# A two-layer language-model tower on one core: the sign weights of the MLP in one part, its phases interleaved, and two steps moved from VectorE to ScalarE and GpSimd

## The chip, the cores and the metric

The kernel runs on one core of a Trainium2 chip. A core has five engines with an instruction queue each: TensorE (PE, its weight loads shown as PEld), VectorE (DVE), ScalarE (ACT), GpSimd (POOL) and SyncE (SP, here only the issue of DMAs). The metric is the device time of one launch in microseconds, all inputs in device memory at the start and the output there at the end.

## The reference

2 x 1024 tokens pass an embedding, two attentions and two feed-forward layers, each added to the residual `h` after a layer norm. What the change touches:

```python
# layer 0 attention, 16 heads of 16
scores = jnp.einsum('bhqd,bhkd->bhqk', q, k) * hs ** (-0.5)
p = jax.nn.softplus(scores)
p = p * p
causal = jnp.tril(jnp.ones((t, t), dtype=p.dtype))
p = p * causal
attn = p / (jnp.sum(p, axis=-1, keepdims=True) + 1e-09)
...
# layer 1 feed-forward, D = 256, H = 1024
alpha = jax.lax.stop_gradient(jnp.mean(jnp.abs(w), axis=1, keepdims=True))
bw = alpha * jnp.sign(w)
return w + jax.lax.stop_gradient(bw - w)
...
h = jnp.einsum('bsd,hd->bsh', x, bw1) + b1
h = jax.nn.gelu(h, approximate=False)
out = jnp.einsum('bsh,dh->bsd', h, bw2) + b2
```

## The kernel before

The program is a row of blocks with a barrier between them: `embed_phase`, then for each of two layers `qkv_phase`, the attention, `proj_phase`, and the experts (layer 0) or the MLP (layer 1). Within a block each engine has its own hand-written order of instructions, tied to the others by semaphores; nothing schedules it. `ps` is the eight banks of PSUM.

**Embedding** (lines 159 to 328). The token rows are gathered, transposed and multiplied, `h` is written by ScalarE (L324). Meanwhile VectorE makes the MLP's weights: the mean magnitude `alpha` (L240, L242), the signs (L251, L255), then `alpha` times the sign in fp32 (L262, L265). TensorE transposes them in 32 blocks (L307), four to a bank; ScalarE copies a bank rounded to fp32r (L328, the high part), VectorE subtracts it from the bank (L272, the low part). A product of two fp32 numbers is made as three fp32r matmuls in `products` (L864): high by high, low by high, high by low.

**Projection of q, k and v** (`qkv_phase`, once in each layer). For each of two batches b there are eight units u of 128 features by 512 tokens. TensorE multiplies (six matmuls), ScalarE writes the first bf16 part of the result to `splits[:, u % 4, 0]` (L468), VectorE the remainder `rest` (L431) and its bf16 rounding (L423), the second part; GpSimd subtracts again (L454), the third part. SyncE stores the three parts to DRAM (L527) and in batch 1 also reloads them, stacked for the attention (L551). The buffer of unit u is free for ScalarE when the store of unit u - 4 has landed. VectorE's order is remainder(u), then rounding(u - 1), so that unit u is rounded only behind the remainder of u + 1.

**Softplus attention** (`softplus_attention`). Eight groups `it` of four heads and one batch, in each 18 units `s` of up to 128 keys by 1024 scores. Of a unit: TensorE makes the scores (L572, L576), VectorE caps them at 40 (L737), ScalarE takes Exp and Ln (L724, L726), VectorE takes the maximum with the score (L747), GpSimd squares (L762), and five units later TensorE multiplies with the values, which carry a column of ones, so that the sums of `p` come with it (L601). A group has two chunks `qc` of 512 queries. After the last unit of a chunk ScalarE copies the transposed result (`act_sums`, L609), TensorE turns it token-major into bank 7 two steps later (`pe_token_major`, L616), and three steps later VectorE normalises it straight from the bank (`dve_norm`: add 1e-9, L622; reciprocal, L625; multiply, L627). `turn` says in which step such a thing stands:

```python
def turn(units, step, lag, after):
    return [qc for qc in range(QC) if step == units.last_unit[units.last[qc]] + lag + after]
```

**MLP** (`mlp_phase`). After the layer norm of a batch, split in high and low parts (L373, L381), there are four chunks c of 512 tokens. `hidden(c)` makes eight units f: six matmuls of 512 columns (L864), Gelu with bias (ScalarE, L1563), its copy to fp32r (L1568) and the low part (VectorE, L1526). `output(c)` makes four token tiles t of 24 matmuls of 256 columns each, and VectorE adds each to `h` (L1535), from where it is stored (L1613). TensorE's order is hidden(0), then for each c all of hidden(c + 1) and then all of output(c); at the end output(3) alone.

## Time and profile before

| | us |
|---|---|
| runs | 1200.23, 1200.51, 1202.57 (median 1200.51) |
| the profiled execution | 1201.88, its span 1199.9 |
| embedding | 0 to 59.4 |
| projection, layer 0 | 59.4 to 120.2 |
| softplus attention | 120.2 to 489.4 |
| projection, layer 1 | 702.6 to 765.1 |
| MLP | 1090.8 to 1199.9 |

Over the span TensorE is busy for 930.4 us (78%), VectorE for 846.3 (71%), ScalarE for 650.6 (54%) and GpSimd for 479.9 (40%); the mean granted TensorE clock is 0.865. Since the blocks are parted by barriers, their lengths add up, and each is to be read by itself: what bounds one block says nothing about the next. An engine's busy share over the whole span is of little use here. Of a timeline row the first number is the start, the second the time, and the bracket says how long the engine sat idle before it and who released it; waits under 0.15 us are not shown.

### The profile page before, as it was taken

To read this page: it belongs to the slowest core of one execution; us is meant where nothing else is said; L and a number is where in the kernel's file an instruction comes from. 1 tells how busy PE (TensorE), PEld (TensorE's weight loads), DVE (VectorE), ACT (ScalarE), POOL (GpSimd) and SP (SyncE) were. 2 spreads that over 40 slices of the span, in tenths; PEclk is the share of its full clock that TensorE was granted. 3 is DMA by queue.
4 is the path that set the end of the run, shared out by engine and by line. 5 is a ranking of instruction groups with operands and counts; after the bars stand their busy time and mean duration, and the time that the engine had idled before them with its cause. 6 is when DMAs were issued, how large, how long until landed. Compare 5 with 4: busy or idle time off the path is not lost. (4 is left out here: it accounts for less than half of the span.)

```text
span 1199.9 us, 17891 instructions
## 1 busy us (share of the span) xinstructions
PE 930.4 (78%) x5667; PEld 531.9 (44%) x5667; DVE 846.3 (71%) x1507; ACT 650.6 (54%) x852; POOL 479.9 (40%) x368
## 2 busy tenths in 40 slices
PE   5877766766766666757999429779998999887999
PEld 4756222222212222644666227434444444346788
DVE  1973899999999999465777485677676776428332
ACT  2533888888888988222333133125554555665451
POOL 5033887887787787114666254600000000004000
PEclk9979587787787877866999759769998999999899
DMA  6226640230330000091222403933124330000001
GB/s 217 91 79 184 106 53 15 39 53 12 41 52 0 0 1 1 1 383 51 89 89 86 145 29 121 207 41 50 30 32 54 54 55 2 2 1 1 14 23 36
DMA packets 46313, 76.19 MB, mean 63 GB/s; under 512 B 7648, under 2 KB 28384, under 8 KB 45856
## 3 DMA queue, kind: packets, MB, share of 16 engines
q1 hardware_dynamic: 41216, 60.80, 22.4%
q0 software_dynamic: 5024, 14.42, 3.7%
q8 instruction: 45, 0.74, 0.3%
q14 instruction: 28, 0.23, 0.1%
HBM read 53.11 MB, written 21.89 MB: 63 GB/s over the span
## 5 line engine op out<-in xcount | busy, mean ns | idle before, releaser
L572 PE MATMUL ps<-stacks 96*128 96x512 bf16 (+7 forms) x768 | 226.8, 373 | 121.0 <-DVE soft_probs L747 106.0
L762 POOL TENSOR_TENSOR soft_probs<-soft_probs 128x1024 f32<-128x1024 f32 x144 | 272.6, 1893 | 73.7 <-DVE soft_probs L747 72.5
L1453 DVE TENSOR_REDUCE mx<-ps 128x1 f32<-128x512 f32 (+3 forms) x384 | 184.2, 549 | 63.8 <-PE ps L1389 55.3
L1436 ACT ACTIVATE probs<-ps 128x1024 f32<-128x1024 f32 (+2 forms) x160 | 148.2, 938 | 125.4 <-PE ps L576 94.8
L572 PEld LDWEIGHTS ps<-stacks 96*128 96x128 bf16 (+1 forms) x768 | 75.1, 107 | 260.1 <-DVE soft_probs L747 190.0
L737 DVE TENSOR_SCALAR soft<-ps 128x1024 f32<-128x1024 f32 x144 | 174.9, 1215 | 16.8 <-PE ps L576 15.1
L747 DVE TENSOR_TENSOR soft_probs<-ps,soft 128x1024 f32<-128x1024 f32 x144 | 175.7, 1220 | 4.7 <-ACT soft L726 3.9
L724 ACT ACTIVATE soft<-soft 128x1024 f32<-128x1024 f32 x144 | 152.0, 1056 | 45.5 <-DVE soft L737 40.5
L726 ACT ACTIVATE soft<-soft 128x1024 f32<-128x1024 f32 x144 | 152.2, 1057 | 4.6
L1386 PE MATMUL ps<-stacks 96*128 96x512 bf16 (+3 forms) x384 | 117.7, 359 | 17.9 <-DVE mx L1453 10.4
L601 PE MATMUL ps<-soft_probs,vg 128*32 128x512 f32 (+3 forms) x768 | 106.4, 650 | 15.7 <-ACT oT L609 10.2
L576 PE MATMUL ps<-mask_kq,identb 128*128 128x128 bf16 x512 | 109.3, 243 | 0.0
L562 POOL COPY vg<-v_attn 128x512 f32<-128x512 f32 (+1 forms) x16 | 9.6, 610 | 201.5 <-PE ps L601 201.4
L1221 PE MATMUL ps<-ew,ffn_xT 128*128 x156 | 76.1, 611 | 0.4 <-issue 0.3
L1386 PEld LDWEIGHTS ps<-stacks 96*128 96x128 bf16 x384 | 37.4, 101 | 83.8 <-DVE mx L1453 63.9
L601 PE MATMUL ps<-probs,vg 128*32 128x512 f32 (+3 forms) x768 | 71.7, 492 | 0.0
L864 PE MATMUL ps<-qkv_x,qkv_w 128*128 128x512 f32 x192 | 55.3, 441 | 13.0 <-DVE rest L431 9.6
L454 POOL TENSOR_TENSOR splits<-rest,splits 128x512 bf16<-128x512 f32 x32 | 37.6, 1179 | 64.7 <-DVE splits L423 64.7
L1151 ACT ACTIVATE ffn_xT<-ffn_xT 128x256 f32<-128x256 f32 x39 | 16.3, 418 | 80.9 <-DVE ffn_xT L1095 80.9
L1552 POOL TENSOR_TENSOR h<-h,b_sb 128x256 f32 x16 | 14.2, 925 | 113.1 <-DVE mlp_xn L356 113.1
L1389 PE MATMUL ps<-mask_qk,identb 128*128 128x128 bf16 x256 | 57.3, 234 | 0.0
L576 PEld LDWEIGHTS ps<-mask_kq,identb 128*128 128x128 bf16 x512 | 56.3, 110 | 2.0
(196 smaller groups left out, 1441.2 us busy)
## 6 DMA issues: line engine op xcount, KB each, us to landing
stacks<-qk_parts SPq DMA_DIRECT2D x192, 128.0 KB, 5.5
qk_parts<-splits SPq DMA_DIRECT2D x32, 384.0 KB, 2.8
ew<-in_expert_w SPq DMA_DIRECT2D x8, 768.0 KB, 9.5
eb<-in_expert_b SPq DMA_DIRECT2D x1, 3072.0 KB, 20.2
raw_w<-in_w SPq DMA_DIRECT2D x2, 1024.0 KB, 9.7
x_rows<-ffn_xn SPq DMA_DIRECT2D x2, 1024.0 KB, 4.8
ffn_xT<-y_rows SPq DMA_DIRECT2D x8, 256.0 KB, 5.4
ew<-y_rows SPq DMA_DIRECT2D x8, 256.0 KB, 5.6
```

Of the source, the lines that this page charges most:

```text
L572: last = nc.tensor.matmul(ps[:, first_bank + bank, col:col + cols], stack[0:rows_, 1, j, i * P:(i + 1) * P], stack[0:rows_, 0, j, q0:q0 + ...
L576: last = nc.tensor.matmul(ps[:, first_bank + bank, col:col + P], identb[:], mask_kq[:], start=False, stop=True)
L601: last = nc.tensor.matmul(ps[32 * j:32 * j + 32, bank, 512 - cols:512], vg[:, i, j, :], prob(u)[:, half, col:col + cols], start=(i == 0), ...
L724: nc.scalar.activation(x, x, ACT.Exp).then_inc(e_done, 1)
L726: nc.scalar.activation(x, x, ACT.Ln, bias=1.0).then_inc(ln_done, 1)
L737: nc.vector.tensor_scalar(units.filled(soft[:, ring(i, s)], s), sc(i, s), CAP, None, ALU.min).then_inc(cap_done, 1)
L747: nc.vector.tensor_tensor(pr, sc(i, v), x, ALU.max).then_inc(mx_done, 1)
L762: nc.gpsimd.tensor_tensor(pr, pr, pr, ALU.mult).then_inc(sq_done, 1)
L1221: last = nc.tensor.matmul(ps[:, s % 2, :], sx[:, s % 2, k, :], ew[:, bass.ds(e, 1), k * 512:(k + 1) * 512], start=(k == 0), stop=(k == KC ...
L1386: scores = nc.tensor.matmul(ps[:, bank, 0:keys], stacks[0:KR, i, 0, j, t * P:(t + 1) * P], stacks[0:KR, i, 1, j, k0:k0 + keys], start=True ...
L1436: nc.scalar.activation(units.filled(probs[:, s % NP], s), units.filled(ps[:, 2 * (s % 2):2 * (s % 2) + 2, :], s), ACT.Exp).then_inc(p_done, 1)
L1453: nc.vector.reduce_max(dst, ps[:, MAX_BANKS[w % 3], 0:keys], AX.X).then_inc(am_done, 1)
```

## The change

Four edits.

**Signs in one part.** The weights are kept as signs alone (1, 0, -1: the two comparisons are exchanged so that the sign comes out right), which one fp32r part holds exactly. The low parts, the steps L262 and L265 and VectorE's part of the transposed copies go. `alpha` of the first matrix becomes the scale of the Gelu; `alpha` of the second is spread over the partitions by two matmuls with a matrix of ones and copied by ScalarE into `alpha2`, and VectorE multiplies each output tile by it before it adds it to `h` in a second instruction. A unit takes four matmuls and an output tile 16.

**MLP interleaved.** TensorE's order is now two hidden units of c + 1, then one output tile of c; VectorE's order follows.

**Second part in `qkv_phase`.** GpSimd makes the rounding right ahead of its own subtraction; VectorE keeps only the remainder.

**Normalising the softplus chunks.** ScalarE copies bank 7 to `o_sb` (step 3 after the chunk), GpSimd adds `tiny` (step 3), VectorE takes the reciprocal (step 5), GpSimd multiplies into `attn` (its step 4, which waits for that reciprocal). TensorE may overwrite bank 7 once ScalarE has copied it. The softmax attention of layer 1 keeps `dve_norm`.

```diff
@@ embedding @@
-                        nc.vector.tensor_scalar(sg[:], w[:], 0.0, None, ALU.is_gt).then_inc(sign_done, 1)
+                        nc.vector.tensor_scalar(sg[:], w[:], 0.0, None, ALU.is_lt).then_inc(sign_done, 1)
...
-                        nc.vector.scalar_tensor_tensor(sg, sg, al, w, ALU.mult, ALU.add).then_inc(eff_done, 1)
...
-                        nc.vector.tensor_tensor(sg[:], w[:], sg[:], ALU.subtract).then_inc(eff_done, 1)
...
+                    for k in range(KC):
+                        nc.vector.tensor_scalar(alpha_diag[:, k, :], ident[:], alpha[:, HC + k:HC + k + 1], None,
+                                                ALU.mult).then_inc(diag_made, 1)
...
-                        nc.vector.tensor_tensor(w_dst(1, n), ps[:, 4 + n % 4, :], w_dst(0, n).bitcast(F32),
-                                                ALU.subtract).then_inc(wT_lo, 1)
...
+                        last = nc.tensor.matmul(ps[:, 0, k * P:(k + 1) * P], ones_f[:], alpha_diag[:, k, :],
+                                                start=True, stop=True)
...
+                    nc.scalar.activation(alpha2[:], ps[:, 0, 0:D], ACT.Copy).then_inc(alpha_row, 1)
@@ qkv_phase @@
-                        nc.vector.tensor_copy(splits[:, u % 4, 1, :], rest[:, u % 4, :]).then_inc(qk_mid, 1)
...
+                            pool.wait_ge(qk_r, 1 + NF * m + u + 1)
+                            nc.gpsimd.tensor_copy(splits[:, u % 4, 1, :], rest[:, u % 4, :]).then_inc(qk_mid, 1)
                             pool.wait_ge(qk_mid, 1 + NF * m + u + 1)
@@ softplus_attention: TensorE, ScalarE, VectorE, GpSimd @@
-            pe.wait_ge(attn_done, 1 + QC * n + qc)
+            pe.wait_ge(taken, 1 + QC * n + qc)
...
+                        for qc in turn(units, s, LAG, 3):
+                            act.wait_ge(o_ps, 1 + QC * it + qc + 1)
+
+                            act.wait_ge(attn_done, reach(QC * it + qc - 1))
+                            nc.scalar.activation(o_sb[:, qc % 2, :], ps[:, 7, :], ACT.Copy).then_inc(o_taken, 1)
...
-                        for qc in turn(units, s, LAG, 3):
-                            dve_norm(dve, 0, it, it, qc, 7, dsum, rden, attn)
+                        for qc in turn(units, s, LAG, 5):
+                            dve.wait_ge(dsum_done, 1 + QC * it + qc + 1)
+                            dve.wait_ge(attn_done, 1 + QC * it + qc)
+                            nc.vector.reciprocal(rden[:], dsum[:]).then_inc(rden_done, 1)
...
+                        for qc in turn(units, s, LAG, 3):
+                            pool.wait_ge(o_taken, 1 + QC * it + qc + 1)
+                            nc.gpsimd.tensor_tensor(dsum[:], chunk(qc)[:, :, :, HD], tiny[:],
+                                                    ALU.add).then_inc(dsum_done, 1)
                         if s < NU:
...
+                        for qc in turn(units, s, LAG, 4):
+                            pool.wait_ge(rden_done, 1 + QC * it + qc + 1)
+                            plain(pool)
+                            nc.gpsimd.tensor_tensor(
...
+                                ALU.mult).then_inc(attn_done, 1)
@@ mlp_phase @@
-                            nc.vector.tensor_tensor(h[:, w, :], h[:, w, :], ps[:, 6 + t % 2, 0:D],
-                                                    ALU.add).then_inc(mo_done, 1)
...
+                        nc.vector.tensor_tensor(scaled[:, w % 4, :], ps[:, 6 + w % 2, 0:D], alpha2[:],
+                                                ALU.mult).then_inc(mo_scaled, 1)
...
+                        nc.vector.tensor_tensor(h[:, w, :], h[:, w, :], scaled[:, w % 4, :],
+                                                ALU.add).then_inc(mo_done, 1)
...
-                                                 ACT.Gelu, bias=b1_sb[:, f:f + 1]).then_inc(hid_f, 1)
+                                                 ACT.Gelu, bias=b1_sb[:, f:f + 1],
+                                                 scale=alpha[:, f:f + 1]).then_inc(hid_f, 1)
...
+                    for c in range(NCH):
+                        for t in range(4):
+                            if c < NCH - 1:
...
+                                for f in (2 * t, 2 * t + 1):
+                                    hidden(c + 1, f)
+                            if t == 0:
+                                pe.wait_ge(hid_lo, 1 + (c + 1) * HC)
+                            output(c, t)
```

How the instructions stand in order, at the places of which the prediction speaks. TensorE at the end of the MLP, before (L864 is `products`; `w1T` the hidden units, `w2T` the output tiles):

```order
L390 MATMUL ps<-ident,mlp_xn 128x128 x16
L864 MATMUL ps<-mlp_x,w1T 128x512 x48
L390 MATMUL ps<-ident,mlp_xn 128x128 x16
L864 MATMUL ps<-mlp_x,w1T 128x512 x48
L864 MATMUL ps<-w2T,hT 128x256 x96
```

and in the changed kernel:

```order
L391 MATMUL ps<-ident,mlp_xn 128x128 x16
L1622 MATMUL ps<-mlp_x,w1T 128x512 x32
L391 MATMUL ps<-ident,mlp_xn 128x128 x16
L1622 MATMUL ps<-mlp_x,w1T 128x512 x8
L1632 MATMUL ps<-w2T,hT 128x256 x16
L1622 MATMUL ps<-mlp_x,w1T 128x512 x8
L1632 MATMUL ps<-w2T,hT 128x256 x16
```

Hidden units and output tiles now alternate, 8 and 16 matmuls at a time, for twelve such pairs; the last four output tiles stand alone.

VectorE in the first batch of `qkv_phase`, before (`rest` the remainder, `splits` the rounding):

```order
L431 SCALAR_TENSOR_TENSOR rest<-ps,splits 128x512 x2
L423 CAST splits<-rest 128x512
L431 SCALAR_TENSOR_TENSOR rest<-ps,splits 128x512
L423 CAST splits<-rest 128x512
L431 SCALAR_TENSOR_TENSOR rest<-ps,splits 128x512
```

and GpSimd there in the changed kernel:

```order
L448 CAST splits<-rest 128x512
L450 TENSOR_TENSOR splits<-rest,splits 128x512
L448 CAST splits<-rest 128x512
L450 TENSOR_TENSOR splits<-rest,splits 128x512
L448 CAST splits<-rest 128x512
```

The rounding has left VectorE's queue, where it stood behind the next unit's remainder, and stands in GpSimd's queue directly before the subtraction of its own unit.

VectorE in the softplus attention around the first chunk that is normalised, before:

```order
L747 TENSOR_TENSOR soft_probs<-ps,soft 128x1024
L621 ISA
L622 TENSOR_SCALAR dsum<-ps 128x16
L625 RECIPROCAL rden<-dsum 128x16
L627 ISA
L627 TENSOR_TENSOR v_attn<-ps,rden 128x4x64
```

and ScalarE in the changed kernel, at the same chunk (L723 is Exp, L725 Ln):

```order
L723 ACTIVATE soft<-soft 128x1024
L725 ACTIVATE soft<-soft 128x1024
L729 ISA
L732 ACTIVATE o_sb<-ps 128x512
L722 REGISTER_ALU
L723 ACTIVATE soft<-soft 128x1024
```

VectorE keeps of the three only the reciprocal, two steps later; the new copy stands on ScalarE between the Ln of one unit and the Exp of the next.

## Rows read from the trace of the kernel before

**Rows 1.** Busy time per stretch: us, each engine's busy us (instructions), granted clock, DMA share, GB/s.

```profile
59.40:120.20 60.80, 44.84 (x224) 36.04 (x224) 31.76 (x74) 22.89 (x44) 22.27 (x17) 0.86 0.41 130
120.20:489.40 369.20, 245.20 (x1472) 84.58 (x1472) 344.88 (x336) 311.24 (x305) 290.28 (x170) 0.77 0.21 30
...
1090.80:1199.90 109.10, 98.72 (x608) 88.52 (x608) 43.50 (x90) 49.49 (x76) 14.19 (x16) 0.95 0.06 20
```

**Rows 2.** Timeline of the MLP: start, us, engine, line, operation [idle before it, releaser].

```profile
1099.91 1.28 ACT L1563 ACT_TABLE_LOAD   x1
...
1101.21 0.69 ACT L1563 ACTIVATE hid<-ps,b_sb 128x512 f32<-128x512 f32 x1
...
1102.47 0.67 ACT L1563 ACTIVATE hid<-ps,b_sb 128x512 f32<-128x512 f32 x1
...
1111.28 0.63 ACT L1568 ACTIVATE hT<-hid 128x512 fp32r<-128x512 f32 x1
...
1115.11 14.22 PE L864 MATMUL ps<-mlp_x,w1T 128*128 128x512 f32 x48 [2.83 <-DVE mlp_x L381]
...
1140.52 11.36 PE L864 MATMUL ps<-mlp_x,w1T 128*128 128x512 f32 x48
...
1151.72 11.53 PE L864 MATMUL ps<-w2T,hT 128*128 128x256 f32 x96
...
1163.08 11.36 PE L864 MATMUL ps<-mlp_x,w1T 128*128 128x512 f32 x48
...
1197.20 0.42 DVE L1535 TENSOR_TENSOR h<-h,ps 128x256 f32<-128x256 f32 x1 [2.41 <-PE ps L864]
```

**Rows 3.** Busy time per stretch, two us of the MLP's second hidden chunk.

```profile
1117.00:1119.00 2.00, 2.00 (x6) 1.61 (x5) 0.00 (x0) 0.90 (x2) 0.00 (x0) 0.50 0.00 0
```

**Rows 4.** Timelines of VectorE and of ScalarE in the softplus attention, one chunk.

```profile
360.14 1.23 DVE L747 TENSOR_TENSOR soft_probs<-ps,soft 128x1024 f32<-128x1024 f32 x1 [0.21 <-ACT soft L726]
361.91 1.23 DVE L737 TENSOR_SCALAR soft<-ps 128x1024 f32<-128x1024 f32 x1 [0.54 <-PE ps L572]
...
364.18 0.17 DVE L622 TENSOR_SCALAR dsum<-ps 128x16 f32<-128x16 f32 x1
...
365.12 1.21 DVE L737 TENSOR_SCALAR soft<-ps 128x1024 f32<-128x1024 f32 x1
...
357.40 0.58 ACT L609 ACTIVATE oT<-ps 128x512 f32<-128x512 f32 x1
357.88 1.05 ACT L724 ACTIVATE soft<-soft 128x1024 f32<-128x1024 f32 x1
```

**Rows 5.** Groups by line, GpSimd: busy us, mean ns of one, idle before and releaser.

```profile
L454 POOL TENSOR_TENSOR splits<-rest,splits 128x512 bf16<-128x512 f32 x32 | 37.6, 1179 | 64.7 <-DVE splits L423 64.7
...
L562 POOL COPY vg<-v_attn 128x512 f32<-128x512 f32 (+1 forms) x16 | 9.6, 610 | 201.5 <-PE ps L601 201.4
...
L769 POOL TENSOR_TENSOR h<-h,bproj_sb 128x256 f32 (+1 forms) x16 | 11.6, 728 | 0.0
```

**Rows 6.** Timelines of both projection stages; last row: busy time in 104 to 118 us.

```profile
97.01 0.69 DVE L431 SCALAR_TENSOR_TENSOR rest<-ps,splits 128x512 f32<-128x512 f32 x1 [5.16 <-ACT splits L468]
...
98.98 0.42 DVE L423 CAST splits<-rest 128x512 bf16<-128x512 f32 x1
...
99.48 1.16 POOL L454 TENSOR_TENSOR splits<-rest,splits 128x512 bf16<-128x512 f32 x1 [7.88 <-DVE splits L423]
...
107.67 0.60 ACT L468 ACTIVATE splits<-ps 128x512 bf16<-128x512 f32 x1 [3.88 <-DMA qk_parts<-splits]
...
732.95 0.60 ACT L468 ACTIVATE splits<-ps 128x512 bf16<-128x512 f32 x1 [1.19 <-DMA qk_parts<-splits]
...
104.00:118.00 14.00, 9.33 (x60) 8.07 (x60) 4.26 (x9) 4.48 (x11) 5.89 (x5) 1.00 0.98 280
```

**Rows 7.** Timeline at the end of the embedding: copies and low parts of the MLP weights.

```profile
53.49 2.05 ACT L328 ACTIVATE w1T<-ps 128x512 fp32r<-128x512 f32 x4
...
56.63 2.47 DVE L272 TENSOR_TENSOR w2T<-ps,w2T 128x512 fp32r<-128x512 f32 x4
```

136 lines of the change are left out of this document (76 added, 60 removed).

## The prediction

> **What bounds the kernel now.** I read the windows per block first, since barriers part the blocks and their lengths add up; then in each changed block the timeline, for what the busiest engine waits. All parts of the change stand in five blocks, and a different thing bounds each.
>
> In the MLP it is TensorE: busy for 98.7 of 109.1 us [rows 1], and from 1115.11 to the last addition at 1197.20 without a gap; its matmuls follow each other and VectorE and ScalarE wait [rows 2]. In the softplus attention it is VectorE: 344.9 of 369.2 us [rows 1]; it is stopped only now and then, as by ScalarE for 0.21 us and by TensorE for 0.54 [rows 4]. ScalarE has 311.2 us there, GpSimd 290.3. In the projections nothing is busy throughout [rows 1]. They are a ring: ScalarE waits 3.88 us for a store to land, and the stores are behind GpSimd, and GpSimd behind VectorE's rounding; from 104 to 118 us the DMA engines are 0.98 busy [rows 6]. The end of the embedding is a chain of copies [rows 7].
>
> **The MLP.** A group of 48 matmuls of 512 columns runs from 1140.52 to 1151.72, 11.20 us or 0.2333 each; 96 of 256 columns from there to 1163.08, 11.36 us or 0.1183 each [rows 2]. The stretch of 82.1 us holds three groups of the first kind and four of the second, 79.0 us, and about 3.0 more: the first group took 14.22 us where others take 11.36 [rows 2], as the clock stood at 0.50, which is 1.2 GHz, after a gap of 2.83 us [rows 2, 3]. With four matmuls for six and 16 for 24 it holds 96 and 256: 22.4 + 30.3 = 52.7 us. The gap ahead of it stays, so I leave the 3.0 in.
>
> Do the others keep up? A pair of hidden units and an output tile takes TensorE 8 x 0.2333 + 16 x 0.1183 = 3.8 us. ScalarE needs 1.26 us for a unit, the step from one Gelu to the next [rows 2], so 2.5; a scale that is read from memory may add a little. VectorE has two low parts and two instructions of some 0.42 us, about 2.2. Only the last chunk waits: its last unit leaves TensorE with one output tile of 1.9 us behind it, ScalarE and VectorE need some 0.5 us more than that for the two units. The end has one more dependent instruction on VectorE: 0.45 us, from the 0.42 of the addition [rows 2]. The first chunk is not a third shorter: a table load holds ScalarE until 1101.19, and it then takes eight units by 1.26 in place of TensorE's 1.40, so it ends at 1111.2 where it ended at 1111.9 [rows 2]: 0.7 us. Sum: 82.1 - 52.7 - 3.0 - 0.5 - 0.45 + 0.7 = **26.2 us less**. Bounds 22 (the first chunk gives nothing, 0.3 us is lost in each pair) and 28 (a lower clock ahead costs nothing).
>
> **The projections.** The remainder that starts at 97.01 is ready at 97.7, its rounding starts at 98.98 only, behind the next remainder, and GpSimd at 99.48 [rows 6]. In the change GpSimd starts at 97.75 and needs a rounding and a subtraction. No row has that rounding. Its nearest is GpSimd's copy of as many elements, 0.61 us; the bound above is a two-operand step, 1.18 [rows 5]; I take 0.61, as it also has one input. So unit 0 leaves at 99.6 in place of 100.64, 1.1 us earlier. Later units gain more: units 3 and 4 had their rounding behind a remainder that itself waited for a store. In batch 0 the same happens, so that batch 1 starts earlier; I estimate 1.9 us in layer 0. In layer 1 TensorE is only just ahead of ScalarE's eighth unit, which waits 1.19 us for a store [rows 6]: 1.1. Behind that the DMA engines are full, so most of the rest can only shift: 0.4 or 0.5 more. **Layer 0: 3.4 less, layer 1: 2.7 less.** GpSimd's pair, 0.61 + 1.18 and some 0.07 to hand over, is 1.86 us a unit, less than the 2.4 that a unit takes in batch 1 (from the first subtraction's end at 100.64 to the block's end at 120.2, by eight [rows 1, 6]). Bounds for each layer: 0 and 4.5.
>
> The Trainium skill speaks against this edit: GPSIMD Engine Reference, section Engine selection, holds elementwise work for VectorE's, GpSimd being about twice as slow with two inputs, though near line rate with one. By twice VectorE's 0.42 us the rounding would be 0.84, and each layer would gain about half a microsecond less, so 1163.5 in all; the trace's copy of 0.61 us sides with the exception for one input.
>
> **The softplus attention.** The three instructions hold VectorE from 364.18 to the next cap at 365.12, 0.94 us [rows 4]. There are 16 such places, of which the last stands behind all units. Of the 0.94 the reciprocal remains, some 0.20 by start-to-start. The copy is new on ScalarE: such a one at 357.40 set the next Exp at 357.88, 0.48 later [rows 4]. Does it cost? ScalarE has 311 of 369 us, but VectorE's maximum of a unit waits for that unit's Ln, with hardly a slack: after that copy VectorE stood 0.21 us [rows 4]. The price lies between 0.21 and 0.48; I take 0.35, since here the place where ScalarE rested during the normalising goes too. Net 0.94 - 0.20 - 0.35 = 0.39, times 15 = 5.9. GpSimd's two steps are covered: it has 290 of 369 us, and the squares are needed only five units later; without that cover they would cost 0.7 to 1.0 a chunk. The bound below the gain is 0.26 a chunk, or nothing, if TensorE's scores are late next; the bound above 0.74. At the tail nothing covers them: 0.94 becomes a copy of 0.6, an addition of perhaps 0.25, the reciprocal of 0.25 and a product of 0.73, the two-operand step of that size [rows 5], with four handovers 2.0: 1.1 more. **4.8 us less.**
>
> **The embedding.** It ends with VectorE's low parts at 59.10 [rows 7]. They go; ScalarE copies at 0.51 us (2.05 for four), from 53.9 behind the new copy of alpha: eight to 58.1. **1.0 less.** The signs and alpha are ready before the last row of `h`; less work than before stands there.
>
> **Sum.** 26.2 + 3.4 + 2.7 + 4.8 + 1.0 = 38.1. The profiled execution took 1201.88, so 1163.8; it lies 1.4 above the median of the runs, from which I count: **1162.5 us**.
>
> **The rivals.** *The softplus attention gives all*: the copy falls into rests of ScalarE; 0.74 x 15 - 1.1 = 10 us in place of 4.8, 1157. For it: ScalarE rests there today. Against it: VectorE's stand of 0.21 behind a copy.
>
> *It gives nothing*: the maximum waits 0.48 and the scores are late; then only the tail is left, +1, 1168. For it: the 0.54 us for TensorE [rows 4].
>
> *The projections give nothing*: a slow rounding (1.18, so 2.4 us a unit) and full DMA engines; 1168.5. For it: the share of 0.98 [rows 6].
>
> *The MLP is no longer TensorE's*: a wait of 0.6 us in each of twelve pairs, for a low part or for the bank; 7 us, 1169.5. Against it: 3.8 against 2.5.
>
> *Slower*: TensorE's clock falls in the interleaved MLP. It stood at 0.50 after a gap of 2.83 us [rows 2, 3] and has 0.77 over the softplus attention, where TensorE is busy two thirds of the time [rows 1]. If the 52.7 us ran at 1.2 GHz, they would be 105, and the kernel 1215. It decides from 38 us of loss on, so if about three quarters of that work ran at the lower level. Against it: the loop has no gap, and the present one holds 1.00 but for its start. The Trainium skill (TensorE: Matmul & The Clock Gate, What's actually happening) has the clock held down by default and released by activity; by that a loop without gaps keeps 2.4 GHz.
>
> That the change doesn't do what it says is excluded by the order: 32, 8 and 16 matmuls stand where 48 and 96 stood.
>
> **How the numbers follow.** The forecast, within 4 us, has 0.62; all of the softplus gain 0.12; none of it 0.12; no gain in the projections 0.09; waits in the MLP 0.03; the clock 0.02 or less. Within each case some 3 us are uncertain; the range of 1155 to 1170 takes in the other cases' times and leaves out about 2 in 10: the clock, and cases that fall together. Of this kernel 0.2% (2.4 us) can be told from no change. Faster 0.97, same 0.01, slower 0.02.
>
> **What would show it.** MLP 83 us long from its barrier, with twelve pairs of 3.8 us and the clock at 1.00 behind the start. The projections 57.4 and 59.8 us long, GpSimd's rounding near 0.6 us and back to back with the subtraction. In the softplus attention 364.4 us, a VectorE wait for Ln of about 0.35 behind each `o_sb` copy, none for GpSimd. I am wrong if any block but these five changes by over 1 us, or if an output tile starts late for VectorE.

## The result and the profile after

The changed kernel takes **1161.7 us** (median of 4 runs, 1159.9 to 1163.65), the kernel before 1201.54 on the same chips (median of 4, 1200.23 to 1202.87). The ratio is 0.9669, 95% interval 0.9647 to 0.969. The profiled execution of the change is 1162.45, its span 1160.7: 39.2 us less than the span of before. Medians here and below leave out one slow execution, of e5 (1272.12 us at a mean granted clock of 0.688 where the others have 0.85 to 0.87).

The page's first part, per engine busy us, share of the span and instructions:

```profile
PE 901.3 (78%) x5479; PEld 505.4 (44%) x5479; DVE 815.1 (70%) x1442; ACT 658.1 (57%) x869; POOL 509.8 (44%) x433
```

TensorE lost 29.1 us of work, VectorE 31.2, GpSimd gained 29.9. That says nothing yet of where the 39.2 went; the blocks do. The windows of the changed kernel over the four large blocks that the change touches (columns as in [rows 1]):

```profile
59.00:118.00 59.00, 44.21 (x225) 35.47 (x226) 26.03 (x58) 23.00 (x45) 31.55 (x35) 0.88 0.42 134
118.00:478.00 360.00, 246.11 (x1473) 84.39 (x1473) 335.31 (x304) 316.75 (x321) 301.86 (x202) 0.76 0.24 31
691.20:751.90 60.70, 47.60 (x224) 38.73 (x225) 28.55 (x66) 23.16 (x45) 31.59 (x34) 0.79 0.42 131
1078.00:1160.70 82.70, 67.75 (x416) 60.09 (x416) 47.58 (x106) 50.70 (x76) 14.12 (x16) 0.93 0.08 26
```

I give a block's length from its first instruction to the first of the next block. By that measure:

| block | before | after | difference | predicted |
|---|---|---|---|---|
| embedding | 59.5 | 59.0 | -0.5 | -1.0 |
| projection, layer 0 | 60.9 | 59.0 | -1.9 | -3.4 |
| softplus attention | 369.1 | 360.0 | -9.1 | -4.8 |
| output projection and experts, layer 0 | 213.5 | 213.2 | -0.3 | 0 |
| projection, layer 1 | 62.3 | 60.7 | -1.6 | -2.7 |
| softmax attention | 306.5 | 305.5 | -1.0 | 0 |
| output projection, layer 1 | 19.2 | 20.7 | +1.5 | 0 |
| MLP | 108.9 | 82.6 | -26.3 | -26.2 |

**MLP.** TensorE's timeline at its start, and at the last chunk (the bracket is the idle time before, and who ended it):

```profile
1102.24 3.59 PE L1622 MATMUL ps<-mlp_x,w1T 128*128 128x512 f32 x8 [6.16 <-DVE mlp_x L382]
1105.66 2.04 PE L1632 MATMUL ps<-w2T,hT 128*128 128x256 f32 x16
1107.54 2.02 PE L1622 MATMUL ps<-mlp_x,w1T 128*128 128x512 f32 x8
1109.40 2.07 PE L1632 MATMUL ps<-w2T,hT 128*128 128x256 f32 x16
1111.30 2.02 PE L1622 MATMUL ps<-mlp_x,w1T 128*128 128x512 f32 x8
1113.16 2.04 PE L1632 MATMUL ps<-w2T,hT 128*128 128x256 f32 x16
...
1149.73 7.77 PE L1632 MATMUL ps<-w2T,hT 128*128 128x256 f32 x64 [0.77 <-DVE hT L1550]
```

A pair, two hidden units and an output tile, follows the last by 3.76 us (1109.40 to 1113.16) without idle time; only the first two hidden units are at the lower clock, behind a gap of 6.16 us; ahead of the last four tiles TensorE waits 0.77 us for VectorE's low part. The clock over the loop:

```profile
1107.40:1149.00 41.60, 41.56 (x267) 37.44 (x265) 22.23 (x44) 29.87 (x44) 0.00 (x0) 1.00 0.10 33
```

**Softplus attention.** VectorE and ScalarE around one chunk's copy, which answers to [rows 4]:

```profile
355.50 1.22 DVE L741 TENSOR_SCALAR soft<-ps 128x1024 f32<-128x1024 f32 x1
...
356.55 0.58 ACT L732 ACTIVATE o_sb<-ps 128x512 f32<-128x512 f32 x1
356.76 1.22 DVE L751 TENSOR_TENSOR soft_probs<-ps,soft 128x1024 f32<-128x1024 f32 x1
357.02 1.04 ACT L723 ACTIVATE soft<-soft 128x1024 f32<-128x1024 f32 x1
357.90 1.21 DVE L741 TENSOR_SCALAR soft<-ps 128x1024 f32<-128x1024 f32 x1
...
358.10 1.06 ACT L725 ACTIVATE soft<-soft 128x1024 f32<-128x1024 f32 x1
...
359.19 1.22 DVE L751 TENSOR_TENSOR soft_probs<-ps,soft 128x1024 f32<-128x1024 f32 x1
...
360.33 0.24 DVE L755 RECIPROCAL rden<-dsum 128x16 f32<-128x16 f32 x1
...
360.49 1.16 DVE L741 TENSOR_SCALAR soft<-ps 128x1024 f32<-128x1024 f32 x1
```

Undisturbed, VectorE starts its next instruction 1.13 or 1.14 us after one of 1.22 (357.90 after 356.76). Behind the copy the maximum has to wait for its unit's Ln, which ends at 359.16, and starts at 359.19 in place of 359.03: in this chunk the copy shows as 0.16 us and not as 0.35. The cap behind the reciprocal starts 0.16 us after it. At the tail, where nothing covers the steps, TensorE stands 2.37 us between the last transposed chunk and the next block (475.62 to 477.99) where it stood 1.28 (488.22 to 489.49): 1.1 more, as forecast.

**Projection.** GpSimd at the start of layer 0's second batch, against [rows 6]:

```profile
95.21 0.69 DVE L428 SCALAR_TENSOR_TENSOR rest<-ps,splits 128x512 f32<-128x512 f32 x1 [5.83 <-ACT splits L464]
...
95.97 0.61 POOL L448 CAST splits<-rest 128x512 bf16<-128x512 f32 x1 [6.73 <-DVE rest L428]
...
96.66 1.17 POOL L450 TENSOR_TENSOR splits<-rest,splits 128x512 bf16<-128x512 f32 x1
...
97.77 0.61 POOL L448 CAST splits<-rest 128x512 bf16<-128x512 f32 x1
```

The rounding takes 0.61 us, the pair 1.80 (95.97 to 97.77), and unit 0 leaves at 97.83 where it left at 100.64. Measured from the block's start, which is itself 0.5 us earlier, that is 2.3 us, where the prediction had 3.0 (1.1 for the unit and 1.9 from batch 0): the first remainder of batch 1 starts 36.2 us behind the block's start where it was 37.5, so batch 0 gave 1.3 in this pair.

### The profile page after: what moved, and what is told of

Same layout as the page of the kernel before. It is cut to its first block and busy times, and to the rows that moved or that the text cites. A ratio compares the mean times of both kernels' runs of the same rounds, so it can differ in the third digit from the quotient of the medians.

```text
span 1160.7 us, 17619 instructions
## 1 busy us (share of the span) xinstructions
PE 901.3 (78%) x5479; PEld 505.4 (44%) x5479; DVE 815.1 (70%) x1442; ACT 658.1 (57%) x869; POOL 509.8 (44%) x433
## 5 line engine op out<-in xcount | busy, mean ns | idle before, releaser
L568 PE MATMUL ps<-stacks 96*128 96x512 bf16 (+7 forms) x768 | 222.8, 368 | 111.1 <-DVE soft_probs L751 95.7
L741 DVE TENSOR_SCALAR soft<-ps 128x1024 f32<-128x1024 f32 x144 | 174.1, 1210 | 16.8 <-PE ps L572 13.9
L723 ACT ACTIVATE soft<-soft 128x1024 f32<-128x1024 f32 x144 | 151.9, 1055 | 30.2 <-DVE soft L741 26.4
L725 ACT ACTIVATE soft<-soft 128x1024 f32<-128x1024 f32 x144 | 152.2, 1057 | 4.6
L597 PE MATMUL ps<-soft_probs,vg 128*32 128x512 f32 (+3 forms) x768 | 109.4, 669 | 15.1 <-ACT oT L605 10.5
L572 PE MATMUL ps<-mask_kq,identb 128*128 128x128 bf16 x512 | 106.8, 239 | 0.0
L1409 PEld LDWEIGHTS ps<-stacks 96*128 96x128 bf16 x384 | 37.1, 100 | 82.8 <-DVE mx L1476 64.0
L1585 POOL TENSOR_TENSOR h<-h,b_sb 128x256 f32 x16 | 14.1, 919 | 114.5 <-DVE mlp_xn L357 114.5
L1011 POOL DMA_INDIRECT y_rows<-ffn_xn,sidx x39 | 38.4, 986 | 41.6 <-DVE ffn_xn L1140 41.3
```

Source lines behind the costliest of these rows:

```text
L568: last = nc.tensor.matmul(ps[:, first_bank + bank, col:col + cols], stack[0:rows_, 1, j, i * P:(i + 1) * P], stack[0:rows_, 0, j, q0:q0 + ...
L572: last = nc.tensor.matmul(ps[:, first_bank + bank, col:col + P], identb[:], mask_kq[:], start=False, stop=True)
L597: last = nc.tensor.matmul(ps[32 * j:32 * j + 32, bank, 512 - cols:512], vg[:, i, j, :], prob(u)[:, half, col:col + cols], start=(i == 0), ...
L723: nc.scalar.activation(x, x, ACT.Exp).then_inc(e_done, 1)
L725: nc.scalar.activation(x, x, ACT.Ln, bias=1.0).then_inc(ln_done, 1)
L741: nc.vector.tensor_scalar(units.filled(soft[:, ring(i, s)], s), sc(i, s), CAP, None, ALU.min).then_inc(cap_done, 1)
```

## The experiments

Twelve experiments, the last of them the changed kernel once more. The lengths of the changed blocks in their profiled executions, by the same measure; cells in bold are those that the kernel's edit touches.

| kernel | median | embedding | proj. 0 | softplus | proj. 1 | MLP |
|---|---|---|---|---|---|---|
| before | 1201.5 | 59.5 | 60.9 | 369.1 | 62.3 | 108.9 |
| changed | 1161.7 | 59.0 | 59.0 | 360.0 | 60.7 | 82.6 |
| e1, normalising back | 1168.57 | 57.6 | 57.3 | **369.7** | 61.2 | 82.7 |
| e2, rounding back | 1166.34 | 59.2 | **62.3** | 359.8 | **62.8** | 84.0 |
| e3, MLP by chunk | 1168.22 | 57.7 | 59.6 | 360.3 | 59.2 | **88.0** |
| e4, copy twice | 1166.55 | 59.1 | 58.2 | **367.7** | 59.9 | 82.7 |
| e5, rounding twice | 1164.98 | 57.8 | **60.9** | 360.2 | **62.8** | 82.6 |
| e6, gap filled | 1158.25 | 59.5 | 60.3 | 360.4 | 59.3 | **78.9** |
| e7, power on GpSimd | 1165.65 | 59.5 | 58.7 | **366.1** | 60.1 | 83.8 |
| e8, kept busy | 1163.07 | 59.1 | **58.5** | 360.6 | **60.9** | 82.8 |
| e9, no reciprocal | 1159.74 | 57.9 | 58.8 | **359.8** | 60.2 | 83.2 |
| e10, transposed earlier | 1154.83 | 59.0 | 59.3 | 360.2 | 59.3 | **77.0** |
| e11, interleave alone | 1201.95 | 59.9 | 63.9 | 370.3 | 61.0 | **107.9** |
| e12, changed again | 1162.83 | 59.4 | 59.9 | 360.6 | 58.8 | 82.7 |

Read the table down the columns first. Where the code is the same, the softplus block agrees within 0.8 us (359.8 to 360.6 in eight executions) or 1.2 (369.1 to 370.3 in the three that normalise on VectorE), and the MLP mostly within 0.2 (82.6 to 82.8); it took 84.0 in e2 and 83.8 in e7, where the clock stayed low longer behind the gap, so that the output tile there took 3.18 and 3.05 us in place of 2.04. But the projections scatter by some 3 us and the embedding by 2, and so do blocks that the table leaves out: the softmax attention takes 303.7 to 306.9, layer 0's output projection and experts 212.8 to 215.0. One pair of traces can't give a small difference in them, and the kernel's median of a few runs carries the scatter of all: e1's lies 6.9 us above the changed kernel's, where its block is 9.7 longer. So I go by the blocks.

### e1: normalising back on VectorE

```diff
-                            nc.scalar.activation(o_sb[:, qc % 2, :], ps[:, 7, :], ACT.Copy).then_inc(o_taken, 1)
...
-                            nc.vector.reciprocal(rden[:], dsum[:]).then_inc(rden_done, 1)
+                        for qc in turn(units, s, LAG, 3):
+                            dve_norm(dve, 0, it, it, qc, 7, dsum, rden, attn)
...
```

> The changed kernel with one part undone: VectorE normalises the softplus chunks again (add, reciprocal, multiply straight from bank 7; no copy on ScalarE, nothing on GpSimd). The softplus block went from 369.0 to 360.0 us with the whole change, where the prediction had 4.8 less. Theory A, the whole 9.0 us are this edit (the copy on ScalarE costs 0.1 to 0.2 us a chunk and not 0.35): the block is 369.0 again, within 0.7, the kernel 1170.7, all other blocks as in the changed kernel. Theory B, the copy does cost 0.35 and some 4 us come from something that the other edits or the clock brought: the block is 365 us and the kernel 1166.5.

Measured: softplus block 369.7, so 9.7 longer. Theory A; the whole difference of the block is this edit's. Over all executions with either form (three and eight) it is 369.7 against 360.3, 9.4 us. The kernel's median, 1168.57, lies midway between the two theories' and does not tell them apart.

### e4: the copy made twice

```diff
+                            nc.scalar.activation(spare[:], ps[:, 7, :], ACT.Copy)
                             nc.scalar.activation(o_sb[:, qc % 2, :], ps[:, 7, :], ACT.Copy).then_inc(o_taken, 1)
```

> The changed kernel with ScalarE's copy of a softplus chunk made twice (the first time into a buffer that nobody reads): what a copy of 0.58 us costs there, 15 places inside the loop and one at the tail. Theory A, copies fall into ScalarE's rests for the most part and cost 0.1 to 0.25 us each: block 1.5 to 4 us longer with 0.6 more at the tail. Theory B, the prediction's price of 0.35: 5.3 + 0.6, so 5.9 us longer. Theory C, the rest is used up by the first copy and the second costs its full step of 0.5: 7.5 + 0.6, so 8.1 us longer.

Measured: 367.7, so 7.7 longer; less 0.6 at the tail it is 0.47 us for each of 15 copies (0.45 against the eight executions' mean), their whole step. Theory C. The same place in this kernel, VectorE and ScalarE:

```profile
359.79 0.58 ACT L733 ACTIVATE spare<-ps 128x512 f32<-128x512 f32 x1
...
360.27 0.59 ACT L734 ACTIVATE o_sb<-ps 128x512 f32<-128x512 f32 x1
360.75 1.05 ACT L724 ACTIVATE soft<-soft 128x1024 f32<-128x1024 f32 x1
361.15 1.22 DVE L743 TENSOR_SCALAR soft<-ps 128x1024 f32<-128x1024 f32 x1
...
362.92 1.23 DVE L753 TENSOR_TENSOR soft_probs<-ps,soft 128x1024 f32<-128x1024 f32 x1 [0.56 <-ACT soft L726]
```

The waits of VectorE and ScalarE in the softplus block, in total us, times, longest: first the kernel before, then the changed one, then this one.

```profile
DVE soft_probs L747 <- ACT soft L726: 3.9, 11, 1.1
ACT soft L724 <- DVE soft L737: 40.5, 71, 1.6
```

```profile
DVE soft_probs L751 <- ACT soft L725: 5.6, 18, 1.1
ACT soft L723 <- DVE soft L741: 26.4, 57, 1.3
```

```profile
DVE soft_probs L753 <- ACT soft L726: 13.3, 24, 1.1
ACT soft L724 <- DVE soft L743: 26.4, 56, 1.3
```

This explains both prices. Before, ScalarE stood 40.5 us for the cap, among it the places where VectorE was normalising. The first copy goes where that wait was: ScalarE's waits fall by 14.1 us, and VectorE's wait for ScalarE grows only from 3.9 to 5.6. The second copy finds no rest there: ScalarE's waits stay at 26.4 and VectorE's grow by 7.7, just what the block grew.

### e9: no reciprocal

```diff
-                            nc.vector.reciprocal(rden[:], dsum[:]).then_inc(rden_done, 1)
...
-                                rden[:].rearrange("p i (j o) -> p i j o", o=1).to_broadcast((P, 4, 4, HD)),
+                                dsum[:].rearrange("p i (j o) -> p i j o", o=1).to_broadcast((P, 4, 4, HD)),
```

> The changed kernel without the reciprocal in the softplus attention: GpSimd multiplies each chunk by its sums in place of their reciprocals (so the division is left out), and VectorE has nothing of the normalising left. It prices what the power of -1 could not, as that took GpSimd 2.91 us. Theory A, VectorE bounds the block and the reciprocal costs its 0.20 us start-to-start: 15 times, 3 us, and one handover less at the tail, 0.3: softplus block 356.8, where the kernels with the reciprocal had 360.0 to 360.6. Theory B, ScalarE and the scores bind as soon as VectorE is faster still: 1 us or less.

Measured: 359.8, which is 0.5 below the mean of the eight executions with the reciprocal and as short as the shortest of them: Theory B's size. VectorE's busy time fell by 1.6 us only (from 335.31 to 333.73), 0.10 for each of 16 reciprocals, so no more than that could come back. Where it went the waits don't show. The changed kernel's wait for the scores and then this one's:

```profile
DVE soft L741 <- PE ps L572: 13.9, 9, 7.5
```

```profile
DVE soft L741 <- PE ps L572: 15.5, 9, 8.3
```

The growth from 13.9 to 15.5 looks like the answer, but other kernels with the same softplus code and the reciprocal have 13.4 (e8) to 15.5 (e3), and over half of it is the one wait at the block's start. That ScalarE or the scores bind now, as Theory B has it, is not shown.

### e7: a power on GpSimd

```diff
-                            nc.vector.reciprocal(rden[:], dsum[:]).then_inc(rden_done, 1)
...
+                            nc.gpsimd.tensor_tensor(rden[:], dsum[:], minus[:], ALU.pow).then_inc(rden_done, 1)
```

> The changed kernel with VectorE's reciprocal in the softplus attention replaced by a power of -1 on GpSimd, a two-operand step on 128 x 16 numbers between its addition and its product. VectorE then has nothing of the normalising left. Theory A, VectorE bounds the block and the reciprocal's 0.20 us start-to-start is worth itself: 15 times 0.20, 3 us, block 357 in place of 360.0, if GpSimd does the power in about the 0.23 us of its addition. Theory B, ScalarE and the scores are late instead, as ScalarE's rests are used up by the first copy (the second copy cost 7.7 us in 16 places): 1 us or less. Theory C, the power takes GpSimd some microseconds, the squares come late for TensorE and the block is longer.

Measured: 366.1, 6.1 longer; Theory C. The instruction by its line (ns min/median/max), and TensorE's wait for the squares, in the changed kernel and then in this one:

```profile
L779 POOL TENSOR_TENSOR rden<-dsum,minus x16: 2909/2912/2952, 156.4 to 480.2; 128x16 f32<-128x16 f32 x16
```

```profile
PE ps L597 <- POOL soft_probs L777: 4.6, 2, 2.6
```

```profile
PE ps L597 <- POOL soft_probs L775: 14.8, 13, 5.3
```

2.91 us for 128 x 16 numbers, where the addition of the same size takes 0.23. TensorE waits 14.8 us for squares, 4.6 in the changed kernel and 5.5 in the kernel before. So GpSimd's two new steps of 0.85 us a chunk are covered, as predicted, and one of 2.9 more is not: the cover of five units is used up somewhere between 0.85 and 3.8 us a chunk.

### e2: rounding back on VectorE

```diff
+                            if u:
+                                rounded(m, u - 1)
+                        rounded(m, NF - 1)
...
-                            nc.gpsimd.tensor_copy(splits[:, u % 4, 1, :], rest[:, u % 4, :]).then_inc(qk_mid, 1)
```

> The changed kernel with one part undone: VectorE makes the bf16 rounding in the projections again, one unit behind its remainders, and GpSimd only the subtraction. Theory A, the edit is worth what the traces of the two kernels differ by: layer 0's projection 2.0 us longer, layer 1's 1.7, together 3.7, the kernel 1165.4. Theory B, the edit is worth the 6.1 us of the prediction and something else took 2.4 us of it away (a bound that stands with either engine): the two blocks are longer by 6.1, the kernel 1167.8. In either case TensorE's granted clock in the second half of layer 1's projection tells whether its fall to 0.50 there belongs to this edit: by A it is 1.00 again, since it was in the kernel before.

Measured: 62.3 and 62.8, the kernel 1166.34. With this rounding I have three executions (before, e2, e11): means 62.4 and 62.0. With it on GpSimd and no other change in the block, nine (changed, e1, e3, e4, e6, e7, e9, e10, e12): 59.0 and 59.9. So the edit is worth 3.4 and 2.2 us, each uncertain by about 1 us (the three executions of layer 0 alone lie 3.0 apart); together 5.6, between the two theories and nearer to B. The 1.9 and 1.6 of the first pair of traces were partly scatter. In the second half of layer 1's projection the clock fell to 0.50 in this kernel too, for 3.5 us, so the fall doesn't belong to the edit, against Theory A's sign.

### e5: the rounding made twice

```diff
+                            nc.gpsimd.tensor_copy(again[:, u % 2, :], rest[:, u % 4, :])
                             nc.gpsimd.tensor_copy(splits[:, u % 4, 1, :], rest[:, u % 4, :]).then_inc(qk_mid, 1)
```

> The changed kernel with GpSimd's rounding in the projections made twice (the first time into a buffer that nobody reads): 0.61 us more for each of 16 units in a layer, the pair 2.4 us in place of 1.8. In the second batch the DMA engines are at 1.0 or above from about 42 us after the block's start until they run empty, a little over 1 us before its end. Over the executions of this code so far (the changed kernel and three of its variants) the projections took 58.5 and 60.3 us in the mean, between 57.3 and 61.2. Theory A, DMA transfers set the pace once the stores and the stack loads overlap: the extra rounding shows where the transfers do not yet bind, in the first batch and once at the end, 0.6 to 3 us a layer. Theory B, the chain of ScalarE, VectorE, GpSimd and store sets the pace throughout: 0.61 for each unit, 8 us or more a layer.

Measured: 60.9 and 62.8, so 1.9 and 2.9 above the nine executions' means, for 16 x 0.61 = 9.8 us more work of GpSimd in each layer. Theory A: most of the extra work costs nothing, and the reason that fits is that the DMA engines set the pace once stores and stack loads overlap. Both numbers are of one execution, and the scatter is as large as they are, but Theory B's 8 us is far off. In layer 0 of the changed kernel, whose block ends at 118.0, the DMA engines are full over these nine microseconds, and their share is still 0.77 in the three behind:

```profile
104.00:107.00 3.00, 0.59 (x3) 0.50 (x4) 0.69 (x1) 0.60 (x1) 1.58 (x2) 1.00 1.09 286
107.00:110.00 3.00, 2.50 (x17) 2.12 (x15) 0.69 (x1) 0.70 (x2) 2.10 (x4) 1.00 1.08 300
110.00:113.00 3.00, 2.18 (x18) 2.18 (x19) 0.69 (x1) 1.82 (x5) 2.49 (x3) 1.00 1.08 360
```

### e8: TensorE kept busy in the projections

```diff
+                            for _ in range(4 if b == 1 and u >= 3 else 0):
+                                nc.tensor.matmul(ps[:, 0, :], w_hl[0][:, 0, 0:P], x_hl[0][:, 0, T:T + 512],
+                                                 start=True, stop=True)
```

> The changed kernel with four matmuls of 512 columns, 0.93 us, whose result nobody reads, put ahead of each of TensorE's units 3 to 7 of the second batch in both projections, where it waits for the remainder. In some executions TensorE's granted clock fell to 0.50 for some 6 us there (in layer 1 of the changed kernel, with both batches' last eight value tiles at 0.156 us a matmul in place of 0.118), in others it did not. Theory A, the fall costs what the layers differ by, at most 1.3 us in layer 1 and nothing that can be told in layer 0, since the transfers end the block: the clock is 1.00 throughout and the blocks take 57.3 to 59.6 and 59.2 to 60.0. Theory B, the extra work itself delays the units: 1 us or more longer than the mean of 58.5 and 60.3.

Measured: 58.5 and 60.9, the kernel 1163.07. In the second batch the clock stayed at 1.00, but no time came back: in layer 1 A had at most 60.0, B at least 61.3, and neither holds. The same three us of the second batch in layer 1, the changed kernel and then this one:

```profile
742.00:745.00 3.00, 3.00 (x12) 2.61 (x11) 0.69 (x1) 1.13 (x2) 2.21 (x3) 0.50 1.07 300
```

```profile
742.00:745.00 3.00, 3.00 (x23) 2.81 (x22) 1.38 (x2) 1.36 (x4) 2.41 (x4) 1.00 1.08 376
```

The clock of layer 1's projection falls at a second place: in the first batch, some 18 to 22 us behind the block's start, where the DMA engines are busy 0.2 to 0.3 of the time. This kernel has that fall, too:

```profile
710.00:712.00 2.00, 2.00 (x6) 1.52 (x6) 0.00 (x0) 0.26 (x1) 1.92 (x3) 0.50 0.01 4
```

The later fall stands in the changed kernel, e1 and e9, the earlier one in these three, in e4 and in e8. The five executions with the earlier fall took 59.9 to 61.2 us, the other five (e3, e6, e7, e10, e12), which have neither, 58.8 to 60.1. So e8 took away one of two falls and kept the one with which its length goes. That is a coincidence of lengths and no experiment: the price of either fall stays open.

### e3: the MLP by chunk

```diff
-                                for f in (2 * t, 2 * t + 1):
+                                for f in range(HC):
                                     hidden(c + 1, f)
```

(on TensorE and on VectorE, both at `t == 0` only)

> The changed kernel with one part undone: in the MLP, TensorE makes all eight hidden units of the next chunk and then the four output tiles, and VectorE follows in that order; four and 16 matmuls as in the changed kernel. Theory A, the interleaving carries the gain of fewer matmuls: ScalarE takes 1.33 us a unit, so 10.6 for the eight that TensorE makes in 7.5; VectorE's first output step stands behind the eighth low part, at about 12.3 us, while TensorE is through with the second tile at 11.3 and its third needs that step: about 1.2 us a chunk lost, three times, less the 0.8 us wait ahead of the last four tiles, which goes. MLP 2.5 to 4 us longer, 86 us, the kernel 1164.9. Theory B, four banks and two output banks are cover enough: within 0.5 us. Theory C, TensorE has to wait for every unit: 3.1 us a chunk, 9 us in all.

Measured: 88.0, 5.4 longer. The place is Theory A's, the third tile of each chunk, and its price is higher than I had it:

```profile
1124.76 3.92 PE L1632 MATMUL ps<-w2T,hT 128*128 128x256 f32 x32
1130.65 4.03 PE L1632 MATMUL ps<-w2T,hT 128*128 128x256 f32 x32 [1.98 <-DVE scaled L1556]
```

Two tiles run, then TensorE stands 1.98 us (1.10, 1.98 and 1.92 in the three chunks, 5.0 in all), since VectorE's first output step stands in its queue behind the eighth low part, and that behind ScalarE's eight units of 1.33 us. The wait of 0.77 us ahead of the last four tiles goes, as forecast. Some 0.6 of the 5.4 are the clock's and not the order's: at 0.50 it cost the first chunk's units 0.9 us here (9.12 in place of 8.18), after which the loop starts 0.3 later, and the units behind the gap 1.9 in place of 1.6.

### e11: the interleaving alone, on the kernel before

```diff
                         for t in range(4):
+                            if c < NCH - 1:
+                                hidden(c + 1, (2 * t, 2 * t + 1))
...
-                        if c < NCH - 1:
-                            hidden(c + 1)
```

(on TensorE and on VectorE; six and 24 matmuls)

> The kernel before, with the interleaved order of the MLP alone (two hidden units of the next chunk, then one output tile, on TensorE and on VectorE), six and 24 matmuls as it was. With four and 16 matmuls the order was worth 5.4 us (88.0 against 82.6). Theory A, the order pays only since fewer matmuls made ScalarE's 1.33 us a unit longer than TensorE's 0.93; before, TensorE took 1.40 and waited for nothing, so the order gives nothing: MLP 108.9 within 0.5, or up to 1 longer as the last chunk's units come late. Theory B, the order is worth some microseconds by itself.

Measured: MLP 107.9, 1.0 less than before; the kernel at a ratio of 0.9992, 0.9978 to 1.0007. The start of the loop shows where the 1.0 us comes from:

```profile
1117.03 4.56 PE L864 MATMUL ps<-mlp_x,w1T 128*128 128x512 f32 x12 [3.24 <-DVE mlp_x L381]
1121.42 3.01 PE L864 MATMUL ps<-w2T,hT 128*128 128x256 f32 x24
1124.27 2.96 PE L864 MATMUL ps<-mlp_x,w1T 128*128 128x512 f32 x12
```

Behind the gap two units take 4.56 us in place of 2.96, 1.6 more, and then the clock is up again; in the kernel before the first group lost 2.9 there (14.22 against 11.36, [rows 2]). The shorter fall is 1.3 us, more than the whole difference. So the order by itself gave nothing, which is Theory A, unless it is what shortened the fall; one execution of each can't tell, and in e2 and e7 the fall's length differed by as much with the same code. With e3 the MLP's 26.3 us split into 20.9 for fewer matmuls alone, 1.0 for the order alone and 4.4 that only the two together give; with the clock's part taken out of both experiments it is about 21.5, nothing, and 5.

### e6: the gap filled

```diff
+                def ahead(c, t):
+                    if c == 0:
+                        return ((0, 1, 2, 3), (4, 5), (6, 7), ())[t]
+                    return (2 * t, 2 * t + 1)
...
-                                if c == 0 and t == 0:
-                                    pe.wait_ge(xlo_done, 1 + 24)
-                                for f in (2 * t, 2 * t + 1):
+                                for f in ahead(c, t):
                                     hidden(c + 1, f)
+                                if c == 0 and t == 0:
+                                    pe.wait_ge(xlo_done, 1 + 24)
```

> The changed kernel with another order at the start of the MLP: the first four hidden units of chunk 1, whose inputs belong to the first batch, are made before the wait for the second batch's low parts (1096.08 to 1102.24 in the trace, where TensorE stood for 6.16 us) and the wait comes ahead of the first output tile; the remaining units of that chunk are put two ahead of the second and two ahead of the third tile. Theory A, the gap takes the work of four units: 4 times 0.93, and the 1.6 us that the first pair of units took above the others at the lower clock: 5.3 us, MLP 77.3 in place of 82.6, the kernel 1156.4. Theory B, the clock stays at 0.50 over the filled stretch and beyond, and an output tile then pays for it: 3.5 us. Theory C, ScalarE and VectorE bind the chunk (units by 1.33 us from 1101.0 on, the first output step behind the fourth low part): within 1 us.

Measured: MLP 78.9, 3.7 less; the kernel 1158.25. Theory B's size within 0.2 us, by half of its mechanism: the clock did not stay low over the filled stretch, the four units ran at 1.00, but TensorE still stood for 2.44 us behind them, and the tile that followed paid.

```profile
1096.91 3.99 PE L1627 MATMUL ps<-mlp_x,w1T 128*128 128x512 f32 x16
...
1103.34 3.58 PE L1637 MATMUL ps<-w2T,hT 128*128 128x256 f32 x16 [2.44 <-DVE mlp_x L382]
```

### e10: the second batch's transposes earlier

```diff
-                    hidden(0)
+                    hidden(0, range(4))
                     transposed(1)
+                    hidden(0, range(4, HC))
```

(on top of e6; the same exchange on TensorE and VectorE)

> The kernel with the filled gap, and its second batch's transposes, their four copies on ScalarE and their low parts on VectorE moved between the fourth and the fifth hidden unit of chunk 0. In the kernel with the filled gap TensorE still stood for 2.44 us, from 1100.90 to 1103.34, and its first output tile then took 3.58 us in place of 2.04, the clock being low. Theory A, the one long gap becomes several short ones, the clock holds, and the first tile starts as soon as the low part of chunk 0's last unit is there: 0.5 us from the start and 1.5 from the tile, MLP 76.9 in place of 78.9. Theory B, ScalarE's row of copies and Gelus is only exchanged in its parts and binds as before, and the clock falls all the same: within 0.5 us of 78.9.

Measured: MLP 77.0, Theory A's 76.9 to 0.1. The last four units of chunk 0 now wait between their matmuls (5.20 us for 16 that take 3.98 when nothing holds them) and no long gap is left. The first tile, and the clock of the stretch around it:

```profile
1099.44 2.12 PE L1640 MATMUL ps<-w2T,hT 128*128 128x256 f32 x16 [0.24 <-issue]
```

```profile
1094.00:1102.00 8.00, 7.36 (x35) 5.20 (x36) 4.63 (x7) 7.81 (x13) 1.94 (x3) 1.00 0.00 0
```

The kernel takes 1154.83 (median of 5; ratio to before 0.9603, 0.9582 to 0.9623). It is the fastest here.

### e12: the changed kernel once more

> The changed kernel itself once more, beside the version with the filled gap and the earlier transposes. What differs between executions of one code: embedding 57.6 to 59.5, projections 57.3 to 60.3 and 59.2 to 61.2, the softplus block within 0.6, the MLP within 0.2. Theory A, these are the bounds of this execution too, median 1161 to 1164, and the other version is 5 us or more faster. Theory B, the order in the MLP moved its time by less than that scatter and the two medians lie within 2.4 us.

Measured, beside e10: 1162.83 (1160.44 to 1163.52), ratio 0.9661, 0.964 to 0.9681. The intervals of e10 and the changed kernel don't meet, and 8.0 us lie between the medians: Theory A. Of the 8.0 the MLP gives 5.7; the rest is scatter of blocks with the same code. One of Theory A's bounds did not hold: layer 1's projection took 58.8, under 59.2.

## Why the prediction was right, and where it was not

**The total**: 1162.5 us forecast, 1161.7 measured; as a gain, 38.1 against 39.8 between the medians. That it came so close is partly luck. In the profiled pair the softplus block gave 4.3 us more than forecast and the softmax attention, which the change doesn't touch, took 1.0 less; the projections gave 2.6 less and the embedding 0.5 less, and layer 1's output projection, which it doesn't touch either, took 1.5 more.

**MLP**: 26.3 us against 26.2, and by the mechanism that was forecast, fewer matmuls on the engine that binds. The pairs take 3.76 (3.8 forecast), and the clock is 1.00 over the loop, so that the rival on the other side did not occur. The Trainium skill (TensorE: Matmul & The Clock Gate, What's actually happening) has the clock held down by default and released by activity, and the trace agrees: the loop without gaps kept 1.00, and the units behind the gap of 6.16 us ran at 0.50. Three terms were off and nearly cancelled. The low clock at the start was left in at 3.0 us and cost 1.6 (3.59 against 2.02), so 1.4 more was gained. The first chunk was to give 0.7 and gave nothing: the loop starts 24.1 us behind the block's start before and after, since ScalarE's unit became 1.33 us and not 1.26 (Gelu with a scale from memory takes 0.77 where it took 0.69), 10.7 us for eight. And the last chunk waits 0.77 in place of 0.5. The bound of 28 does not follow from its condition; 26.2 + 3.0 is 29.2. What the forecast did not say is that it held for the new order only: by e3 it would have been 5.4 us less in the old one.

**Softplus attention**: the mechanism was right, the size of one term was not. The step that failed is "The price lies between 0.21 and 0.48; I take 0.35". Reciprocal and copy together cost 0.94 - (9.1 + 1.1) / 15 = 0.26 us a chunk where I had 0.55, and 0.24 by the means of all executions (9.4 us). In the chunk shown 0.16 is the copy's; since taking out the reciprocal gave at most 0.5 us, 0.03 a chunk (e9), the copy's price is 0.16 to 0.24. I had noted that ScalarE's rest beside the normalising would go, and counted that against the edit; yet where VectorE no longer stands, ScalarE makes the copy in the time in which it waited (its waits fell by 14.1 us in e4's rows), so the copy took the place of the rest. The wait of about 0.35 for Ln behind each copy, which was to show the price, is not there: 5.6 us in 18 waits where it was 3.9 in 11. 0.48 is the right price once that rest is used up, as e4 shows. The rival "gives all", 10 us, came nearest. The 0.20 for VectorE's reciprocal was too high as well.

**Projections**: the rounding's 0.61 us and GpSimd's start right behind the remainder were right; batch 0 gave 1.3 us in the profiled pair where 1.9 was forecast. The lengths are 59.0 and 59.9 by nine executions, against 57.4 and 59.8 forecast; the gains 3.4 and 2.2 against 3.4 and 2.7. With an uncertainty of about 1 us the agreement of layer 0's gain to a tenth is luck: the trace from which it was forecast, 60.9, was the shortest of the three of its code, whose mean is 62.4. That the DMA engines bound the end stood in the forecast, and e5 bears it out. The Trainium skill's rule that GpSimd takes about twice VectorE's time for elementwise work with two inputs and is near line rate with one (GPSIMD Engine Reference, Engine selection) agrees with the trace in the order of the two, less in their size: the subtraction takes GpSimd 1.17 us, where VectorE's low part in the MLP, a subtraction of as many elements with both inputs in SBUF, takes 0.69, 1.7 times as long; the rounding takes 0.61 where VectorE took 0.42, 1.45 times.

**Embedding**: 58.7 in the mean of twelve executions with the edit and 59.7 of two without, 1.0 as forecast, but with a scatter of 2 us. With the edit nearly all of the scatter lies ahead of the block's end. From the start of TensorE's last group of embedding products to the next block it is 10.24 us in the kernel before (49.27 to 59.51) and 11.09 in e11, and 8.9 to 9.0 in all twelve with the edit (50.05 to 59.00 in the changed kernel). So the end became 1.3 to 2.1 us shorter, by more than forecast. Whether the edit lengthens what stands ahead of it is open.

**Elsewhere**: I had said that I am wrong if another block changes by over 1 us. Layer 1's output projection did, 19.2 to 20.7; but the same code took 19.1 or 19.2 in ten of the twelve experiments and 20.6 or 20.7 in e6 and e12, so it is scatter, not an effect. The softmax attention's 1.0 lies within its scatter of 3.

What stays open: why blocks scatter as they do between executions of one code, what the falls of the clock in the projections cost, what bounds the softplus block once the reciprocal is gone, and how deep GpSimd's cover there is.

## What to carry to other kernels

Work that is moved onto an engine costs little as long as it fills a rest, and whether that rest is there must be read after the edit: removing work from one engine can free the very place on the other, and a second such instruction then costs its full step. Before a gain from less work on the busiest engine is booked, ask in which order its helpers now queue: here about a fifth of the MLP's gain needed the new order too, which alone was worth 1.0 us at most. Where executions of one code scatter by as much as an edit gives, take the block's length from all variants that share its code.

## What the hardware showed that was not expected

- TensorE's granted clock fell to 0.50 for 3 to 7 us in the middle of a projection in some executions of the same code, where TensorE waits for remainders, and stayed at 1.00 in others; the DMA engines were full there in the second batch (1.08) and busy 0.2 to 0.3 of the time in the first. Its other fall, behind a gap in the MLP (6.16 us in the changed kernel, 5.3 in e3 and e9, 2.83 in the kernel before), came in every execution that had one, lasted longer in some than in others, and moved to whatever stood behind the gap (3.59 us for a pair of units in the changed kernel, 3.58 for a tile in e6); with the gap broken into short ones it went (e10).
- A power on GpSimd took 2.91 us for 128 x 16 numbers, an addition of that size 0.23.
- VectorE's low part of a hidden unit, with both inputs in SBUF, took 0.83 us (median of 8) while GpSimd added the bias to `h`, and 0.69 in each of the 24 behind that. The Trainium skill (SBUF — State Buffer, Who interferes with whom) states that a VectorE instruction with two SBUF inputs contends with a GpSimd instruction that reads SBUF; the trace agrees.

```profile
L1550 DVE TENSOR_TENSOR hT<-hid,hT x8: 677/826/1183, 1090.3 to 1099.1; 128x512 fp32r<-128x512 f32 x8
...
L1550 DVE TENSOR_TENSOR hT<-hid,hT x24: 691/693/694, 1105.9 to 1149.0; 128x512 fp32r<-128x512 f32 x24
```
